# A conv, Mamba and mixture-of-experts layer on 8 cores: the Mamba output projection moves out of the residual stream into the sums that read it, and the program's order is rewritten

## The chip, the cores and the metric

The kernel runs on the 8 cores of one Trainium2 chip. The 32 clips of the batch are split, 4 to a core, all cores run the same program, and nothing is exchanged between them. The metric is the device time of the slowest core, in microseconds (us). Engines are named as in the profile: PE is TensorE's matmul side and PEld its weight loads, DVE is VectorE, ACT is ScalarE, POOL is GpSimd, SP is SyncE, which here only issues DMAs.

## The reference, cut to what matters

```python
def _L0_attn_ref(hidden_states, ...):          # a Mamba block forward, one backward
    ...
            y = ys.transpose(1, 0, 2) + x * D
            y = y * jax.nn.silu(z)
            return y @ out_w.T                 # [.., 128] -> [.., 64], the output projection
        ...
        return (fwd + bwd) * 0.5
def _L0_ffn_ref(x, gate_w, gate_b, W1, b1, W2, b2):   # 8 experts, the best 2 of them weighted
    ...
    h = _L0_tok_ref(x, ...)                    # depthwise conv, norm over the clip, PReLU
    h = h + _L0_attn_ref(_layernorm(h, axis=-1), ...)
    h = h + _L0_ffn_ref(_layernorm(h, axis=-1), ...)
    return h
```

Everything is float32. A clip has 375 tokens of 64 channels. The state space scan has 128 inner channels with 16 states each, in both directions.

## The kernel before

Each core has 4 clips. A clip and a direction make a *unit*, so there are 8 units (n = 0 to 7), and each unit's scan is done in 4 *steps*, 32 steps in all, numbered 0 to 31. For a step, PE replicates the drive `du` over the states ("du" job, into `ps_du`, two slots), ACT makes the decays (`dec`), DVE multiplies the drive with B (two halves, into `ps_b`) and scans it (two halves, `states`), and POOL weights the states with C. Small products on PE are called *jobs*. They rotate through 3 PSUM banks (`ps_job`) in the order of one list: a job may start only when the job three places ahead of it has been taken out of its bank by ACT or DVE. A float32 product on PE shows in the trace as two passes, so "x12" in a matmul row is 6 products.

The order on every engine is written out in tables. `BEFORE` lists what runs ahead of the steps, `BESIDE` what runs beside each step (for DVE beside each of four points in a step), `AFTER` what follows them; `GATING_AT` spreads the 16 small gating operations of a clip over points. Engines run strictly in this order, and PE's list also fixes the bank of each job. SP's queue writes B and C (`bc`) and `delta` of each unit to DRAM and reads them back replicated (`bcrep`, `drep`).

Names that come up: `sum n` adds up unit n's weighted states on PE (skip term and 16 products of 32 columns each); `gate n` multiplies the sum with silu(z) on DVE, into the buffer `yz`; `out c` sums on PE, for clip c, the stream `h` (through an identity) and the two projected directions, and `add c` on ACT copies that back to `h`; `ecen c` centres the new `h` over channels and `evar c` gives its variance, from which ACT and DVE make the normed `eun`; `logit c` is the gate's product; `hid c, e` is the first layer of expert e (375 columns), with GELU on ACT; `exp c, p` is the second layer for a pair of experts, 6 products with 125 columns of `hidden` as weights and 64 moving columns each (`last exp` for the last clip); `prod` weights them on DVE; `cwt c` transposes the gate weights; `base c` (for clips 2 and 3 `late base`) adds bias and residual `h` in token rows, after which DVE writes `result`. The `last sum` operations end the last clip on DVE. `warm` and `late warm` are products whose result nobody reads. `spread` makes the decays of unit 0 without the trip through DRAM.

## Time and profile before

| | us |
|---|---|
| median of 3 runs (lowest to highest) | 274.71 (274.53 to 275.15) |
| the profiled execution's own time | 273.95 |
| its span, first to last instruction, slowest core (core 7) | 272.1 |
| spans of the 8 cores | 265.4 to 272.1 |
| PE busy, share of the span | 209.6 (77%) |
| DVE busy | 206.6 (76%) |
| ACT busy | 160.6 (59%) |
| POOL busy | 145.2 (53%) |

The span is that of the slowest core. The own time of the execution is 1.85 us longer than the span, which lies around the first and the last instruction. Busy shares are means over stages with different limits: the program has a head (to about 38 us on core 7), 32 scan steps, and a tail after the last scan (from 231 us).

### The profile page before, as it was taken

To read this page: it belongs to the slowest core of one execution; us is meant where nothing else is said; L and a number is where in the kernel's file an instruction comes from. 1 tells how busy PE (TensorE), PEld (TensorE's weight loads), DVE (VectorE), ACT (ScalarE), POOL (GpSimd) and SP (SyncE) were. 2 spreads that over 40 slices of the span, in tenths; PEclk is the share of its full clock that TensorE was granted. 3 is DMA by queue.
4 is the path that set the end of the run, shared out by engine and by line. 5 is a ranking of instruction groups with operands and counts; after the bars stand their busy time and mean duration, and the time that the engine had idled before them with its cause. 6 is when DMAs were issued, how large, how long until landed. Compare 5 with 4: busy or idle time off the path is not lost.

```text
span 272.1 us, 2932 instructions; the slowest of 8 cores (265.4 to 272.1 us)
## 1 busy us (share of the span) xinstructions
PE 209.6 (77%) x864; PEld 123.2 (45%) x864; DVE 206.6 (76%) x286; ACT 160.6 (59%) x287; POOL 145.2 (53%) x66
## 2 busy tenths in 40 slices
PE   0898576461978985696667995997885999999994
PEld 0764142120425422233213635844443957577783
DVE  0536578987999799999999599999999379304232
ACT  2227739639881889779956595672966045152720
POOL 0500000289998759995959977597654096004000
PEclk9999968868697999586597996599999558996895
DMA  6600294880679470189367469038000000000000
GB/s 126 173 0 0 49 220 97 161 228 27 157 140 198 96 132 14 56 179 205 73 126 172 112 123 207 11 81 158 0 4 1 0 0 17 0 0 2 0 14 14
DMA packets 17215, 22.97 MB, mean 84 GB/s; under 512 B 2276, under 2 KB 16208, under 8 KB 17200
## 3 DMA queue, kind: packets, MB, share of 16 engines
q1 hardware_dynamic: 16912, 22.63, 39.1%
q10 hardware_dynamic: 288, 0.16, 0.3%
q8 instruction: 7, 0.11, 0.2%
q14 instruction: 8, 0.07, 0.1%
HBM read 20.48 MB, written 2.30 MB: 84 GB/s over the span
## 4 chain that ended last, share of the span: by engine, by line
PE 38%; DVE 19%; DMA 15%; issue 14%; ACT 7%; POOL 4%; SPq 2%; DVEq 0%; ACTq 0%; POOLq 0%
PE ps_job L524 29%; DVE states L1094 8%; PE ps_b L524 5%; DVE ps_b L1080 5%; DMA delta_scratch<-delta 5%; DMA bcrep<-bc_scratch 4%; PE ps_du L524 4%; ACT dec L869 3%; DMA w_average<-in_average 2%; DMA bc_scratch<-bc 2%; DMA drep<-delta_scratch 2%; ACT L736 1%; POOL states L1173 1%; SPq L490 1%; SPq L478 1%
## 5 line engine op out<-in xcount | busy, mean ns | idle before, releaser
L1173 POOL TENSOR_TENSOR states<-states,bcrep 128x1500 f32<-128x1500 f32 (+1 forms) x32 | 105.7, 3319 | 19.6 <-DVE states L1094 19.6
L1094 DVE TENSOR_TENSOR_SCAN states<-dec,ps_b 128x750 f32<-128x750 f32 x64 | 107.1, 1700 | 3.4 <-ACT dec L814 1.9
L869 ACT ACTIVATE dec<-drep,decay 128x374 f32<-128x374 f32 x112 | 57.7, 593 | 11.5 <-DVE states L1094 6.3
L1080 DVE TENSOR_TENSOR ps_b<-ps_du,bcrep 128x750 f32<-128x750 f32 x64 | 58.0, 934 | 4.7 <-PE ps_du L524 4.4
L524 PE MATMUL ps_du<-du,w_sel_d 128*128 128x375 f32 x64 | 32.8, 615 | 18.2 <-DVE ps_b L1080 13.0
L742 ACT ACTIVATE hidden<-ps_job,w_cols 128x375 f32<-128x375 f32 x32 | 18.2, 574 | 35.1 <-PE ps_job L524 34.7
L524 PE MATMUL ps_job<-eun,w_w 128*128 128x375 f32 x64 | 31.6, 629 | 4.6 <-ACT bc L742 2.0
L524 PE MATMUL ps_job<-w_w,hidden 128*125 128x64 f32 x144 | 27.7, 360 | 7.1 <-DVE x_or_prod L976 4.0
L524 PEld LDWEIGHTS ps_job<-w_w,hidden 128*125 128x125 f32 x144 | 27.9, 282 | 9.4 <-issue 5.8
L736 ACT ACT_TABLE_LOAD x22 | 28.2, 1283 | 3.4 <-DVE states L1094 1.5
L1147 POOL TENSOR_TENSOR series<-exp_part,series 128x750 f32<-128x750 f32 x3 | 5.4, 1806 | 43.1 <-ACT series L798 43.1
L524 PEld LDWEIGHTS ps_du<-du,w_sel_d 128*128 128x128 f32 x64 | 13.0, 231 | 33.2 <-issue 27.9
L1142 POOL TENSOR_TENSOR x_or_prod<-x_or_prod 125x768 f32<-125x768 f32 (+2 forms) x9 | 10.2, 1134 | 27.9 <-DVE x_or_prod L976 27.5
L524 PE MATMUL ps_job<-states,w_sum_n 128*32 128x375 f32 x256 | 21.9, 481 | 1.3 <-POOL states L1173 1.2
L524 PEld LDWEIGHTS ps_job<-eun,w_w 128*128 128x128 f32 x64 | 14.8, 250 | 16.4 <-issue 10.0
L524 PE MATMUL ps_b<-w_average 128*128 128x128 f32 x34 | 8.5, 425 | 7.8 <-DMA w_average<-in_average 7.8
L524 PEld LDWEIGHTS ps_job<-states,w_sum_n 128*32 128x32 f32 x256 | 7.5, 109 | 15.1 <-issue 11.0
L976 DVE TENSOR_TENSOR x_or_prod<-ps_job,weight 125x384 f32<-125x384 f32 x12 | 6.6, 550 | 9.9 <-PE ps_job L524 9.9
L524 PE MATMUL ps_job<-un,w_conv_rep 128*128 128x375 f32 x32 | 11.4, 500 | 3.4 <-DVE yz L1105 2.3
L524 PE MATMUL ps_job<-xs,w_wbc 128*32 128x375 f32 x16 | 7.5, 567 | 7.1 <-ACT bc L742 5.5
L899 DVE SCALAR_TENSOR_TENSOR h<-x_or_prod,w_cols,h 128x375 f32<-128x375 f32 x8 | 5.7, 708 | 7.4 <-ACT h L757 7.2
L524 PEld LDWEIGHTS ps_b<-w_average 128*128 128x128 f32 x34 | 7.3, 313 | 8.6 <-DMA w_average<-in_average 7.8
(127 smaller groups left out, 268.1 us busy)
## 6 DMA issues: line engine op xcount, KB each, us to landing
bcrep<-bc_scratch SPq DMA_DIRECT2D x28, 375.0 KB, 7.2
drep<-delta_scratch SPq DMA_DIRECT2D x28, 187.5 KB, 4.5
bcrep<-bc_scratch SPq DMA_DIRECT2D x8, 187.5 KB, 4.9
delta_scratch<-delta SPq DMA_DIRECT2D x3, 375.0 KB, 2.6
x_or_prod<-in_x SPq DMA_DIRECT2D x2, 375.0 KB, 6.2
w_w<-in_w SPq DMA_DIRECT2D x1, 512.0 KB, 5.2
delta_scratch<-delta SPq DMA_DIRECT2D x2, 187.5 KB, 8.5
out<-result SPq DMA_DIRECT2D x4, 93.8 KB
```

The costliest lines, as they stand in the source:

```text
L478: sp.dma_start(drep[ND * k:ND * k + ND, n % 2], dl_dram[:, n].rearrange("(g d) t -> d g t", g=DG))\
L524: return pe.matmul(*args, skip_group_check=True, **kw)
L736: act.preload_act_table_set(name)
L742: act.activation(to, bank(job)[0:rows, 0:columns], func, **kw).then_inc(taken(job), 1)
L869: ins = act.activation(dec[:, step % DEC_SLOTS, k * T + 1:k * T + T], drep[:, n % 2, g, seg(r)], ACT.Exp, scale=decay[:, 1, at:at + 1])
L899: v.scalar_tensor_tensor(h[:, n], x[:, n, parity, at:at + T], col("tok_w", tap), h[:, n], ALU.mult, ALU.add).then_inc(tap_added[n], 1)
L976: ins = v.tensor_tensor(prod[:, experts], outputs[0:CT, 0:PAIR * CHUNKS * CH].rearrange("p (e c n) -> p e c n", e=PAIR, c=CHUNKS), weight[ ...
L1080: v.tensor_tensor(ps_b[:, part].rearrange("p (a b) -> p a b", b=T), ps_du[:, step % 2, 0:T].unsqueeze(1).to_broadcast([P, NG // 2, T]), bc ...
L1094: v.tensor_tensor_scan(states[:, step % ST_SLOTS].rearrange(flat)[:, part][:, order], dec[:, step % DEC_SLOTS, r + i * half:r + i * half + ...
L1142: g.tensor_tensor(prod[:, 0:half], prod[:, 0:half], prod[:, half:2 * half], ALU.add).then_inc(gathered, 1)
L1147: g.tensor_tensor(series[:, at], exp_part[:, at], series[:, at], ALU.subtract).then_inc(series_ready, 1)
L1173: g.tensor_tensor(states[:, step % ST_SLOTS, part], states[:, step % ST_SLOTS, part], bcrep[:, n % 2, 1, part], ALU.mult)\
```

## The change

1. `out` and `add` are gone. `gate n` writes over `sz` of its own unit instead of the two-slot `yz`, and no longer waits for `out` of the clip ahead. `ecen c` is now one sum of three products: the centred `h`, and both directions through `wo_centered`, the output weights centred over channels and halved. These weights are made once on chip by a new job `woc` (two products on PE, one copy on ACT) from a new input `wot`, which is one more DMA on SP's queue in the head. `h` keeps the value ahead of the block, so every `base c` adds the two projected directions itself: 6 more products of 64 moving columns.
2. Warm-up products. Head: 5 entries instead of 17; each entry is now 4 products of 32 weight columns each, side by side, with 128 moving columns. The 5 `late warm` are gone. Seven new entries of 4 products with 384 moving columns stand in PE's list between the jobs. Six write into the slot of the next du in the list (du 3, 7, 15, 18, 24 and 30) and wait, as that du does, until the drive of the step that used the slot is done; the seventh writes into the bank of `exp 2, 3`, right ahead of it.
3. The du replications are entries of PE's table now, where before each stood at the head of the step ahead of it. All tables are written anew, for PE, ACT, DVE and POOL, and so is `GATING_AT`.

```diff
-                elif kind == "out":
-                    rows = slice(CH * (n % 2), CH * (n % 2) + CH)
-                    mm(to[rows, 0:T], w["ident"][rows, rows], h[rows, n // 2], start=True, stop=False)
-                    pe.wait_ge(wo_halved, 1)
+                elif kind == "woc":
+                    for r in range(2):
+                        m = mm(to[:, P * r:P * r + P], w["wot"][:, r], w["twin"][0:CH, 0], start=True, stop=True)
+                    m.then_inc(job_ready, 1)
+                elif kind == "ecen":
+                    mm(to[:, 0:T], w["twin"][:, n % 2], h[:, n // 2], start=True, stop=False)
                     for r in range(2):
                         wait_taken(pe, ("sum", 2 * n + r))
-                        m = mm(to[rows, 0:T], w["wo"][:, r], yz[:, r], start=False, stop=(r == 1))
+                        m = mm(to[:, 0:T], wo_centered[:, r], sz[:, 2 * n + r], start=False, stop=(r == 1))
                     m.then_inc(job_ready, 1)
...
+            def keep_warm(entry):
+
+                kind, n = WARMED[entry]
+                if kind == "du":
+                    wait(pe, drive_ready, 2 * (n - 1))
+                    to = ps_du[:, n % 2]
+                else:
+                    wait(pe, job_taken[n % BANKS], n // BANKS)
+                    to = ps_job[:, n % BANKS]
+                if entry[0] == "warm" and entry[1] < EARLY_WARMS:
+                    wait_loaded(pe, "average")
+                    moving = w["average"][:]
+                else:
+                    wait_loaded(pe, "sel_d")
+                    moving = w["sel_d"][:, 0:3].rearrange("p a b -> p (a b)")
+                for t in range(0, P, WARM_COLUMNS):
+                    columns = slice(t, t + WARM_COLUMNS)
+                    mm(to[columns, 0:moving.shape[1]], w["average"][:, columns], moving, start=True, stop=True)
...
+                pe.wait_ge(wo_halved, 1)
                 for ch in range(CHUNKS):
-                    m = mm(to[0:CT, CH * ch:CH * ch + CH], h[rows, n // 2, ch:T:CHUNKS], w["ident"][rows, rows],
-                           start=False, stop=(ch == CHUNKS - 1))
+                    columns = to[0:CT, CH * ch:CH * ch + CH]
+                    mm(columns, h[rows, n // 2, ch:T:CHUNKS], w["ident"][rows, rows], start=False, stop=False)
+                    for r in range(2):
+                        m = mm(columns, sz[:, 2 * n + r, ch:T:CHUNKS], w["wo"][:, r], start=False, stop=(ch == CHUNKS - 1 and r == 1))
...
-                if 0 < step < STEPS - 1:
-                    replicate_du(step + 1)
...
-                if c:
-                    wait_job(v, ("out", c - 1))
-                v.tensor_tensor(yz[:, r], bank(("sum", n))[:, 0:T], sz[:, n], ALU.mult).then_inc(taken(("sum", n)), 1)
+                v.tensor_tensor(sz[:, n], bank(("sum", n))[:, 0:T], sz[:, n], ALU.mult).then_inc(taken(("sum", n)), 1)
```

**The head on PE.** From the first product to the first projection of clip 0; `ps_b<-w_average` and `ps_du<-w_average` are the warm-up products, the products with `mean_var`, `dev`, `h` and `sq` are the norm's chain, `w_conv_rep` the projections `x`. Before:

```order
L524 MATMUL ps_b<-w_average 128x128 x3
L524 MATMUL ps_job<-w_dtw,w_xdt 128x128 x2
L524 MATMUL ps_b<-w_average 128x128 x6
L524 MATMUL ps_job<-mean_var,w_average 128x1
L524 MATMUL ps_b<-w_average 128x128
L524 MATMUL ps_job<-dev,w_average 128x1
L524 MATMUL ps_b<-w_average 128x128 x5
L524 MATMUL ps_job<-h,w_twin 64x377 x4
L524 MATMUL ps_b<-w_average 128x128 x2
L524 MATMUL ps_job<-sq,w_average 128x377 x2
L524 MATMUL ps_job<-un,w_conv_rep 128x375 x8
```

After, on the same engine and from the same place:

```order
L541 MATMUL ps_du<-w_average 32x128 x8
L541 MATMUL ps_job<-w_dtw,w_xdt 128x128 x2
L541 MATMUL ps_du<-w_average 32x128 x8
L541 MATMUL ps_job<-mean_var,w_average 128x1
L541 MATMUL ps_job<-dev,w_average 128x1
L541 MATMUL ps_job<-h,w_twin 64x377 x4
L541 MATMUL ps_job<-sq,w_average 128x377
L541 MATMUL ps_du<-w_average 32x128 x4
L541 MATMUL ps_job<-sq,w_average 128x377
L541 MATMUL ps_job<-un,w_conv_rep 128x375 x4
L541 MATMUL ps_job<-xs,w_wbc 32x375
L541 MATMUL ps_job<-un,w_conv_rep 128x375 x4
```

The warm-up products between `dev` and `h` are gone, four narrow ones stand between the two variances, and the B and C product of unit 0 (`w_wbc`) has moved ahead of the second half of the projections.

**DVE from step 29 to step 31.** `ps_b<-ps_du,bcrep` is half a step's drive, `states<-dec,ps_b` half a scan, `yz` (now `sz`) the gate of unit 6, `x_or_prod<-ps_job,weight` a `prod` of clip 1, `eun` the norm of clip 2. Before:

```order
L1080 TENSOR_TENSOR ps_b<-ps_du,bcrep 128x750
L976 TENSOR_TENSOR x_or_prod<-ps_job,weight 125x384
L1080 TENSOR_TENSOR ps_b<-ps_du,bcrep 128x750
L1094 SCALAR_TENSOR_TENSOR states<-dec,ps_b 128x750
L961 TENSOR_TENSOR eun<-cen,ps_job 128x375
L1094 SCALAR_TENSOR_TENSOR states<-dec,ps_b 128x750
L1080 TENSOR_TENSOR ps_b<-ps_du,bcrep 128x750
L1105 TENSOR_TENSOR yz<-ps_job,sz 128x375
L976 TENSOR_TENSOR x_or_prod<-ps_job,weight 125x384 x2
L1080 TENSOR_TENSOR ps_b<-ps_du,bcrep 128x750
L976 TENSOR_TENSOR x_or_prod<-ps_job,weight 125x384
```

After:

```order
L1115 TENSOR_TENSOR ps_b<-ps_du,bcrep 128x750
L1011 TENSOR_TENSOR x_or_prod<-ps_job,weight 125x384
L1138 TENSOR_TENSOR sz<-ps_job,sz 128x375
L996 TENSOR_TENSOR eun<-cen,ps_job 128x375
L1129 SCALAR_TENSOR_TENSOR states<-dec,ps_b 128x750 x2
L1011 TENSOR_TENSOR x_or_prod<-ps_job,weight 125x384
L1115 TENSOR_TENSOR ps_b<-ps_du,bcrep 128x750 x2
L1129 SCALAR_TENSOR_TENSOR states<-dec,ps_b 128x750
L1011 TENSOR_TENSOR x_or_prod<-ps_job,weight 125x384
```

The gate of unit 6 and `eun` of clip 2 have moved from behind half a scan and a drive to ahead of the scans of step 29, and the three `prod` that stood between the two drives of step 30 and behind them now stand one scan apart.

**The tail on PE.** From the sum of unit 7 to the residual sum of clip 2 (`late base 2`, in `ps_du`). Before:

```order
L524 MATMUL ps_job<-states,w_sum_n 32x375 x16
L524 MATMUL ps_job<-w_ident,weight 24x125
L524 MATMUL ps_job<-h,w_ident 64x375
L524 MATMUL ps_job<-yz,w_wo 64x375 x2
L524 MATMUL ps_du<-w_average 128x128
L524 MATMUL ps_job<-h,w_twin 128x375
L524 MATMUL ps_job<-w_w,hidden 125x64 x6
L524 MATMUL ps_job<-sq,w_average 128x375
L524 MATMUL ps_du<-w_average 128x128
L524 MATMUL ps_job<-w_w,hidden 125x64 x6
L524 MATMUL ps_du<-w_b,weight_t 125x192
L524 MATMUL ps_du<-w_ident,h 125x64 x3
```

After:

```order
L541 MATMUL ps_job<-h,w_twin 128x375
L541 MATMUL ps_job<-sz,wo_centered 128x375 x2
L541 MATMUL ps_job<-w_w,hidden 125x64 x6
L541 MATMUL ps_job<-sq,w_average 128x375
L541 MATMUL ps_du<-w_b,weight_t 125x192
L541 MATMUL ps_du<-w_ident,h 125x64
L541 MATMUL ps_du<-w_wo,sz 125x64 x2
L541 MATMUL ps_du<-w_ident,h 125x64
L541 MATMUL ps_du<-w_wo,sz 125x64 x2
```

The three products of `out 3` and two late warm-ups are gone ahead of the variance and two products have joined `ecen 3`. The residual sum has grown from 4 products to 10 (the last pair of rows stands there a third time), and it has moved ahead of the last expert pair of clip 2; between the two stands the one warm-up entry of the tail.

## Rows read from the trace of the kernel before

**Rows 1.** Span and mean granted clock of three cores.

```profile
core 1: 265.4 us, clock 0.865
...
core 6: 266.3 us, clock 0.844
core 7: 272.1 us, clock 0.836
```

**Rows 2.** Stretches of core 7: length, busy time (instructions) per engine, PEclk, DMA share, GB/s.

```profile
66.07:210.00 143.93, 112.06 (x492) 57.96 (x493) 138.78 (x156) 104.30 (x187) 114.84 (x42) 0.85 0.52 108
...
209.99:227.06 17.07, 16.55 (x53) 12.34 (x53) 11.00 (x18) 5.08 (x8) 9.55 (x5) 0.50 0.02 7
...
247.54:254.36 6.82, 6.82 (x17) 4.41 (x18) 2.38 (x13) 1.72 (x3) 2.70 (x3) 0.50 0.00 0
...
264.60:268.20 3.60, 3.51 (x14) 2.76 (x13) 0.66 (x3) 0.00 (x0) 0.00 (x0) 0.50 0.00 0
```

**Rows 3.** DVE on core 7: start, us, instruction, idle before it and its releaser.

```profile
41.38 3.32 DVE L1094 TENSOR_TENSOR_SCAN states<-dec,ps_b 128x750 f32<-128x750 f32 x2 [1.94 <-ACT dec L814]
...
59.22 1.79 DVE L1080 TENSOR_TENSOR ps_b<-ps_du,bcrep 128x750 f32<-128x750 f32 x2 [1.30 <-PE ps_du L524]
...
66.07 0.55 DVE L932 TENSOR_TENSOR un<-cen,ps_job 128x377 f32<-128x377 f32 x1 [1.83 <-ACT ps_job L781]
...
95.22 3.33 DVE L1094 TENSOR_TENSOR_SCAN states<-dec,ps_b 128x750 f32<-128x750 f32 x2 [1.46 <-ACT dec L869]
...
154.03 0.95 DVE L1080 TENSOR_TENSOR ps_b<-ps_du,bcrep 128x750 f32<-128x750 f32 x1 [3.09 <-PE ps_du L524]
...
214.02 0.56 DVE L976 TENSOR_TENSOR x_or_prod<-ps_job,weight 125x384 f32<-125x384 f32 x1 [2.47 <-PE ps_job L524]
```

**Rows 4.** Head and first steps on core 7: the same columns, PE, POOL, DVE.

```profile
14.62 2.48 PE L524 MATMUL ps_b<-w_average 128*128 128x128 f32 x10
22.62 5.31 PE L524 MATMUL ps_job<-un,w_conv_rep 128*128 128x375 f32 x16 [1.14 <-DVE un L932]
64.94 10.00 POOL L1173 TENSOR_TENSOR states<-states,bcrep 128x1500 f32<-128x1500 f32 x3
81.72 0.52 DVE L1105 TENSOR_TENSOR yz<-ps_job,sz 128x375 f32<-128x375 f32 x1
```

**Rows 5.** The same warm-up products of the head on core 6.

```profile
13.34 1.36 PE L524 MATMUL ps_b<-w_average 128*128 128x128 f32 x10
```

**Rows 6.** PE around the experts of clip 1, core 7.

```profile
208.32 2.38 PE L524 MATMUL ps_job<-w_w,hidden 128*125 128x64 f32 x12 [2.53 <-DVE eun L961]
211.23 5.27 PE L524 MATMUL ps_job<-w_w,hidden 128*125 128x64 f32 x24 [0.53 <-DVE yz L1105]
```

**Rows 7.** Residual sums and an expert pair on PE, core 7.

```profile
222.48 1.52 PE L524 MATMUL ps_job<-w_ident,h 64*125 64x64 f32 x6
243.83 2.17 PE L524 MATMUL ps_job<-w_w,hidden 128*125 128x64 f32 x12
266.59 1.52 PE L524 MATMUL ps_du<-w_ident,h 64*125 64x64 f32 x6
```

**Rows 8.** From the last gate to `ecen 3`, core 7.

```profile
237.44 0.84 PE L524 MATMUL ps_job<-h,w_ident 64*64 64x375 f32 x2
238.21 1.48 PE L524 MATMUL ps_job<-yz,w_wo 128*64 128x375 f32 x4
239.72 0.48 ACT L826 ACTIVATE h<-ps_job 64x375 f32<-64x375 f32 x1 [1.91 <-PE ps_job L524]
240.25 0.90 PE L524 MATMUL ps_job<-h,w_twin 128*128 128x375 f32 x2
```

**Rows 9.** Products of 32 weight columns each, side by side: one unit's sum.

```profile
234.57 2.74 PE L524 MATMUL ps_job<-states,w_sum_n 128*32 128x375 f32 x32
```

**Rows 10.** Expert products of the last clip on ACT, core 7 (their pace is PE's).

```profile
250.63 0.57 ACT L742 ACTIVATE hidden<-ps_job,w_cols 128x375 f32<-128x375 f32 x1 [4.42 <-PE ps_job L524]
251.88 0.57 ACT L742 ACTIVATE hidden<-ps_job,w_cols 128x375 f32<-128x375 f32 x1 [0.68 <-PE ps_job L524]
```

More of the change, by code:

```diff
@@ new lines @@
+        30: [('hid', 2, 1), ('base', 1), ('hid', 2, 2), ('hid', 2, 3), ('hid', 2, 4), ('hid', 2, 5), ('exp', 2, 0),
+            ('hid', 2, 6), ('exp', 2, 1), ('sum', 7), ('hid', 2, 7), ('cwt', 2), ('ecen', 3), ('exp', 2, 2), ('evar', 3),
+            ('late base', 2)],
+        31: [('warm', 1002), ('exp', 2, 3), ('hid', 3, 0), ('logit', 3), ('hid', 3, 1), ('hid', 3, 2), ('hid', 3, 3),
+            ('last exp', 0), ('hid', 3, 4), ('hid', 3, 5), ('last exp', 1), ('hid', 3, 6), ('hid', 3, 7), ('cwt', 3),
+            ('last exp', 2), ('last exp', 3), ('late base', 3)],
@@ L197 @@
 BELOW_ALL = 3e38
-JOB_KINDS = {"mean", "gvar", "cen", "var", "wdt", "x", "z", "dt", "bc", "spread", "out", "ecen", "evar", "logit", "cwt", "hid",
+JOB_KINDS = {"mean", "gvar", "cen", "var", "wdt", "x", "z", "dt", "bc", "spread", "woc", "ecen", "evar", "logit", "cwt", "hid",
              "exp", "base", "sum"}
@@ L203, with warmed @@
 NUMBER = {job: i for i, job in enumerate(e for e in ORDER if e[0] in JOB_KINDS)}
+def warmed(order):
+    targets, next_du, next_job = {}, None, None
+    for entry in reversed(order):
+        if entry[0] == "du":
+            next_du = entry
+        elif entry[0] in JOB_KINDS:
+            next_job = ("job", NUMBER[entry])
+        elif "warm" in entry[0]:
+            targets[entry] = next_du or next_job
+    return targets
+WARMED = warmed(ORDER)
 def clip_and_direction(n):
@@ L821, in beside @@
                     take(entry, bc[:, n % 2])
-                elif kind == "add":
-                    job = ("out", n)
-                    rows = slice(CH * (n % 2), CH * (n % 2) + CH)
-                    wait_job(act, job)
-                    act.activation(h[rows, n // 2], bank(job)[rows, 0:T], ACT.Copy).then_inc(taken(job), 1)
                 elif kind == "half wo":
@@ L829, in beside @@
                     act.activation(w["wo"][:], w["wo"][:], ACT.Copy, scale=0.5).then_inc(wo_halved, 1)
+                elif kind == "woc":
+                    take(entry, wo_centered[:].rearrange("p a b -> p (a b)"), ACT.Copy, scale=0.5)
                 elif kind == "ecen":
```

194 lines of the change are left out of this document (96 added, 98 removed), and 4 rows, old and new, of the table BESIDE.

## The prediction, made before the changed kernel ran

> **What bounds the kernel now.** I read the cores first. The same program takes 265.4 us on core 1 and 272.1 us on core 7, whose mean granted clock is lower, 0.836 against 0.865 [rows 1]; core 6 has 0.844 and takes 266.3. So a few us of this kernel hang on where TensorE's clock falls, and the slowest core sets the time. I follow core 7.
>
> Then the busy time by stretches [rows 2]. From 66 to 210 us DVE is busy 138.78 of 143.93 us: the scans are DVE's, and only 5.15 us of idle can be won there. From 210 us PE is busy 16.55 of 17.07 us and then nearly always, while DVE idles more and more: the last 60 us are PE's, both beside the last two steps and behind them. In that stretch the clock stands at half (0.50, the 1.2 GHz level) three times, 17.07, 6.82 and 3.60 us long.
>
> Last the waits. The reader is to see in DVE's rows where it stood idle and who ended it [rows 3], since these are the only places where an earlier PE or ACT gives anything before 210 us; behind that every pass taken from or put on PE counts.
>
> **The change part by part.** All terms are against core 7 of the profiled execution.
>
> *First steps.* DVE waits 1.94 us for the decays of step 0, 1.30 us for du 3, 1.83 us for the variance of clip 2 [rows 3]. The new tables put the PReLU of the second pair and a du into the first wait, the delta of unit 1 and its du earlier, and on ACT the variance right behind the decays of step 4. At most 5.1 us. A bound takes most of it away: gate 0 moves half a scan ahead, but needs the sum of unit 0, and that needs POOL's fourth weighting; three of them run from 64.94 to 74.94, the sum takes 2.74 us [rows 9] and its skip product some 0.8, so the gate cannot come before about 78.5 where it came at 81.72 [rows 4]. Behind it a half scan (1.65) where there was none, so step 7 begins 1.5 us earlier if POOL stays as it is, and up to 2 us more if POOL gets its delta operations sooner, as the earlier du allows. I take -2.5, between -1.5 and -5.1.
>
> *Head.* 34 warm-up passes of full width become 40 narrow ones, four at a time, and none is left between `dev` and `h`. What they did is seen where the same ten passes take 1.36 us on core 6 [rows 5] and 2.48 us on core 7 [rows 4]: on core 6 the clock had risen by 13.3 us, on core 7 it had not. Without them the centring and variance products surely run at the lower level on all cores, and perhaps the 16 passes of the projections, 5.31 us here [rows 4], up to twice that. Against it, the B and C product is four places earlier. I put the cost at 0 inside the -2.5, since DVE's gain there is cut by POOL anyway and has 2.6 us of slack; the bad case is a rival. `woc` (two products and a copy of 256 columns) and one more load lie beside a PE and a queue that wait for other things; I cost them nothing, and 1 us if PE were not waiting there.
>
> *Middle.* The wait of 1.46 us for decays at 95.22 comes from ACT's long block of x and z, which waits for the bank that gate 0 empties; with the gate earlier it goes: -1.4. The 3.09 us at 154.03 [rows 3] are du 20 behind eight `hid` and `out 1`. `out 1` is gone, and du 20 now stands one `hid` ahead; but du 19 stands behind two `hid` that themselves wait for gate 3, which may cost half a us: -2.6. Warm-up entries here stand where PE waits for DVE's drives; one has 8 passes of 32 weight columns. By the unit's sum, 32 passes in 2.74 us [rows 9], four side by side take 0.34 us at full clock, so an entry 0.7 us, at half clock 1.4. Behind each stands a du, or jobs and then a du, for which DVE waits next; each has over 3 us of scans as cover. Cost 0, bound +1 for all if two of six meet a late du.
>
> *Experts of clip 1.* The 12 passes at 208.32 waited for `eun`, the 24 at 211.23 for the gate of unit 6 [rows 6]. Both DVE operations are now ahead of step 29's scans. `eun` comes 0.7 us earlier, and the 0.5 us between the pieces goes: -1.0 (-1.2 to 0). That DVE no longer stands 2.47 us [rows 3] is worth nothing at the end, since PE is behind.
>
> *Residual sums.* Each has 12 more passes with 125 weight columns and 64 moving. The same shape: 0.253 us per pass in `base 1` at half clock and again in the last one, 1.52 us for six [rows 7]; 0.18 in an expert pair at full clock, 2.17 us for twelve [rows 7]. `base 1` lies in the half-clock stretch: +3.0. `base 2` at full clock: +2.2. The last one, after which only three DVE additions come, at half clock: +3.0 (2.2 at full). `base 0` lies in DVE's part, 0.
>
> *Out and ecen of clip 3.* From 237.44 to 240.25 PE does `out 3`, a late warm-up and waits for ACT's copy [rows 8]: 2.8 us go, with some 0.6 for two late warm-ups ahead of them. Two products of 375 columns join `ecen 3`, 1.25 us by the four passes in 1.48 [rows 8]. -2.2. Between the variance and the last clip's experts one warm-up entry (+0.7) replaces two late ones (-0.6): +0.1.
>
> Sum: -2.5 - 1.4 - 2.6 - 1.0 + 3.0 + 2.2 + 3.0 - 2.2 + 0.1 = -1.4 us. The profiled execution's own time is 273.95, so 272.55; the median of the runs lies 0.76 above that execution, so I predict 273.3.
>
> The largest positive terms rest on the price of a pass with 125 weight columns and 64 moving, for which the trace has 0.18 to 0.25 us. The Trainium skill, TensorE: Matmul & The Clock Gate, LDWEIGHTS (loading the stationary operand), makes a load take its columns divided by 1.2 GHz, here 104 ns. If such a load were all that a pass costs, 36 passes would be 3.7 us in place of 8.2 and the sum -5.9. The rows have this shape at about twice the rule, and they decide.
>
> **The rivals.**
>
> *Slower: the clock stays down in the tail.* The clock fell at 247.54, after a stretch of expert pairs and a residual sum, with PE busy all the time [rows 2]. The change lengthens just this stretch by 12 such passes and takes the late warm-ups out. If it falls one expert pair earlier and rises later, `base 2` and a pair cost 12 x 0.07 and 12 x 0.04 more (a pair's pass at half clock is 0.22, 24 in 5.27 [rows 6]), 1.4 us, and four more `hid` run at half clock. Those are seen at 1.25 us each, 250.63 to 251.88 [rows 10], where four passes at full clock are 0.63 (16 passes in 5.31 [rows 4]): 2.5 us. Together +3.9: 277.2. It decides for slower once more than 2 us of it come true, three `hid`. Against it: the one tail warm-up entry stands right there.
>
> *Faster: the warm-up entries hold the clock.* One stands ahead of the variance of clip 2, before the 17.07 us at half clock. If that stretch ran at full clock, seven products of 375 columns would save 0.62 us each, 4.4 us: 268.9. For it: the entries stand before stretches where the clock fell. Against it: an entry is 0.7 us, and the clock fell there with PE called busy, so idleness was not its cause.
>
> *Slower: a cold head.* If the 16 projection passes run at the lower level, they cost up to 5.3 us, of which the 2.6 us of slack hide half: 276.0. It decides from 3.3 us on. The Trainium skill, the same page, Why this matters for your kernels, says that idle gaps between bursts of matmuls bring the lower clock back; by that rule the gap left between `dev` and `h` is the risk. The trace bears this out so far as core 7's ten passes show the lower level though warm-ups ran.
>
> *No change.* The gains before 210 us are lost again to new waits behind gates and warm-up waits (POOL's weighting, du 18 behind `sum 3`): half of 6.5 us lost gives 276.5, a fifth lost gives 274.6, no change.
>
> **How the numbers follow.** Forecast 0.37, slower by the tail clock 0.25, faster by the clock 0.17, cold head 0.11, no change 0.10. A measurement of this kernel can tell about 0.2% from no change, here 0.55 us, so faster is below 274.2. The forecast's own range is 271.8 to 275.0; of its 0.37 I count 0.30 faster, 0.04 same, 0.03 slower. With 0.17 of the clock case and 0.02 of a warm head: faster 0.49. Same: 0.04 and 0.09 of the no-change case, 0.13. Slower 0.38. The range leaves out a tenth on each side: from 268.9, the clock case's time, to 277.8, just over the tail's.
>
> **What would show it right or wrong.** In the changed profile, on a core with core 7's clock: DVE's waits at steps 4, 9 and 20 gone or under 0.6 us; the last scan ended by about 222 us in place of 231; the 18 passes of 64 columns in the last residual sum about 4.5 us long, where 6 took 1.52; from the last scan to the end longer than now by 7 us or more. The clock's three stretches at half rate would be about as long as now; if they are shorter, the second rival, if the one around 250 us is longer, the first. A first scan later than 41.4 us means a cold head. The prediction is wrong if the time moves by over 3 us, which only the clock or a stall that I did not see can do.

## The result and the profile after

| | before | changed |
|---|---|---|
| median (lowest to highest), us | 274.93 (274.53 to 278.43) | 289.11 (288.44 to 289.83) |
| ratio, 95% interval | | 1.0496 [1.0449, 1.0543] |
| the profiled execution's own time, us | 273.95 | 288.44 |
| its slowest core's span, us | 272.1 | 286.6 |
| PE busy in it, us | 209.6 | 234.7 |

The change is 5% slower, 14 us, where I forecast 273.3 and at most 277.8. In some executions part of the cores hold a lower clock than the rest; the medians and ranges here and below count these executions, the ratios leave them out.

The cores first, as in [rows 1]:

```profile
core 0: 286.3 us, clock 0.802
...
core 4: 286.6 us, clock 0.749
...
die 0 (median of its cores): 284.2 us, clock 0.802
die 1 (median of its cores): 284.5 us, clock 0.760
```

All cores are longer, so it is no matter of one core. I follow core 0, whose records show full rate and half rate alone. Of all cores it has the most half rate in the tail. Its busy time in the stretches that answer to [rows 2]: length, busy time (instructions) of PE, PEld, DVE, ACT, POOL, granted clock, DMA share, GB/s.

```profile
66.07:210.00 143.93, 117.53 (x528) 59.48 (x528) 135.65 (x154) 106.62 (x187) 118.04 (x44) 0.82 0.52 107
213.87:234.35 20.48, 20.48 (x63) 14.70 (x63) 14.34 (x30) 5.71 (x9) 11.80 (x6) 0.50 0.02 5
251.42:268.49 17.07, 17.07 (x59) 12.13 (x58) 4.52 (x20) 5.76 (x9) 3.39 (x3) 0.50 0.02 6
275.31:282.21 6.90, 6.90 (x26) 5.58 (x25) 1.94 (x4) 0.00 (x0) 0.00 (x0) 0.50 0.00 0
```

Up to 210 us PE has 5.5 us more to do, and DVE is busy 3 us less in the same time. Behind that the clock's half-rate stretches (0.50, the 1.2 GHz level) are 20.48, 17.07 and 6.90 us long, where core 7 had 17.07, 6.82 and 3.60; PE does not idle in them. From `logit 2` to PE's end (the marks of the next table) the 8 cores stand at half rate for 29.0 to 40.5 us, 40.5 on core 0; before it was 11.9 to 21.1 us.

To see where the 14 us arise I cut each core's run at two marks, the first pass of `logit 1` and of `logit 2` (`w_gate_w,eun` in PE's rows), and at the end of PE's last product. A mark tells when PE comes to a job, which also depends on the job's place in PE's list, so what counts is what is still late at a later mark. Medians over the 8 cores of one profiled execution each, in us:

| kernel | logit 1 at | logit 1 to 2 | logit 2 to PE's end |
|---|---|---|---|
| before | 170.4 | 44.8 | 49.8 |
| changed | 169.7 | 48.1 | 63.2 |
| short_bases | 169.0 | 44.8 | 50.8 |
| algebra_only | 169.8 | 46.8 | 57.6 |
| order_only | 172.3 | 44.9 | 51.7 |
| no_mid_warms | 165.3 | 48.8 | 59.7 |
| base_0_short | 169.7 | 44.6 | 63.2 |
| old_head | 166.4 | 47.9 | 61.0 |
| dense_bases | 168.4 | 47.1 | 56.5 |
| fill_base_2 | 168.4 | 47.8 | 62.9 |
| mixed_1 | 165.9 | 47.0 | 49.5 |
| mixed_2 | 167.9 | 46.2 | 49.5 |
| mixed_3 | 164.6 | 48.0 | 53.0 |
| mixed_1_warms | 171.6 | 43.8 | 49.6 |

So of the loss nothing lies ahead of `logit 1`, but nothing is won there either, 3.3 us lie between the marks and 13.4 behind the second. DVE's rows say the same of the first part: the scan of step 23 ends at 175.1 us in the median, before at 175.3. The last scan ends at 226.6 us, before at 229.1; I had asked for 9 us of gain there.

The first part in DVE's rows, as in [rows 3]: start, us, instruction, idle before it and its releaser, core 0 of the changed kernel.

```profile
37.73 0.16 DVE L944 TENSOR_TENSOR dev<-ps_job,mean_var 128x1 f32<-128x1 f32 x1 [2.38 <-PE ps_job L541]
...
44.82 3.31 DVE L1129 TENSOR_TENSOR_SCAN states<-dec,ps_b 128x750 f32<-128x750 f32 x2
...
61.59 1.79 DVE L1115 TENSOR_TENSOR ps_b<-ps_du,bcrep 128x750 f32<-128x750 f32 x2 [3.64 <-PE ps_du L541]
...
81.16 1.72 DVE L1129 TENSOR_TENSOR_SCAN states<-dec,ps_b 128x750 f32<-128x750 f32 x1 [2.15 <-PE ps_job L541]
...
189.44 0.95 DVE L1115 TENSOR_TENSOR ps_b<-ps_du,bcrep 128x750 f32<-128x750 f32 x1 [2.01 <-PE ps_du L541]
...
209.77 0.55 DVE L1138 TENSOR_TENSOR sz<-ps_job,sz 128x375 f32<-128x375 f32 x1 [2.69 <-PE ps_job L541]
```

The waits at steps 9 and 20 are gone, as forecast. Others stand in their place: for the mean of clip 1 in the head (2.38), du 3 (3.64, was 1.30), `sum 0` (2.15), du 26 (2.01) and `sum 6` (2.69). The first scan comes at 44.82 where it came at 41.38. It was not a cold head that did this: the 16 passes of clip 0's projections take 2.75 and 2.79 us, at full rate as before (5.31 in one piece, [rows 4]).

```profile
22.60 2.75 PE L541 MATMUL ps_job<-un,w_conv_rep 128*128 128x375 f32 x8
...
26.63 2.79 PE L541 MATMUL ps_job<-un,w_conv_rep 128*128 128x375 f32 x8
```

The second part begins at the residual sum of clip 0, which I had costed at nothing. PE, core 0 of the changed kernel:

```profile
182.22 0.59 PE L541 MATMUL ps_job<-w_b,weight_t 24*125 24x192 f32 x2
182.74 0.55 PE L541 MATMUL ps_job<-w_ident,h 64*125 64x64 f32 x2
183.22 0.89 PE L541 MATMUL ps_job<-w_wo,sz 128*125 128x64 f32 x4
184.05 0.56 PE L541 MATMUL ps_job<-w_ident,h 64*125 64x64 f32 x2
...
186.59 1.56 PE L541 MATMUL ps_job<-eun,w_w 128*128 128x375 f32 x2
187.95 1.46 PE L541 MATMUL ps_du<-du,w_sel_d 128*128 128x375 f32 x2
```

From 182.22 to 186.59 PE does this sum; behind it stands du 26, and DVE waits for it until 189.44. The sums of clips 1, 2 and 3, and the first product behind each of the first two (columns as above):

```profile
223.18 1.00 PE L541 MATMUL ps_job<-w_b,weight_t 24*125 24x192 f32 x2
...
228.88 1.56 PE L541 MATMUL ps_job<-eun,w_w 128*128 128x375 f32 x2
...
247.97 0.58 PE L541 MATMUL ps_du<-w_b,weight_t 24*125 24x192 f32 x2
248.48 0.55 PE L541 MATMUL ps_du<-w_ident,h 64*125 64x64 f32 x2
...
252.68 1.51 PE L541 MATMUL ps_job<-w_sel_d,w_average 128*32 128x384 f32 x8
...
276.30 1.00 PE L541 MATMUL ps_du<-w_b,weight_t 24*125 24x192 f32 x2
277.23 0.68 PE L541 MATMUL ps_du<-w_ident,h 64*125 64x64 f32 x2
277.84 1.10 PE L541 MATMUL ps_du<-w_wo,sz 128*125 128x64 f32 x4
...
281.11 1.10 PE L541 MATMUL ps_du<-w_wo,sz 128*125 128x64 f32 x4
```

The 18 passes of the last one take 4.98 us (277.23 to 282.21), where I had asked for "about 4.5" and six took 1.52 [rows 7].

### The profile page after: what moved, and what is told of

Its sections match the earlier page's. It is cut to its first block, busy times and chain, and to the rows that moved or that the text cites. A ratio compares the mean times of both kernels' runs of the same rounds, so it can differ in the third digit from the quotient of the medians.

```text
span 286.6 us, 3130 instructions; the slowest of 8 cores (282.7 to 286.6 us)
## 1 busy us (share of the span) xinstructions
PE 234.7 (82%) x960; PEld 134.3 (47%) x960; DVE 205.3 (72%) x286; ACT 164.6 (57%) x288; POOL 145.3 (51%) x66
## 4 chain that ended last, share of the span: by engine, by line
PE 56%; DVE 18%; issue 13%; POOL 6%; ACT 4%; DMA 2%; DVEq 0%; POOLq 0%
PE ps_job L541 43%; PE ps_du L541 10%; DVE states L1129 7%; DVE ps_b L1115 5%; POOL states L1206 4%; PE ps_b L541 3%; DMA x_or_prod<-in_x 2%; ACT dec L852 2%; DVE h L934 1%; DVE x_or_prod L1011 1%; POOL delta L1184 1%; POOL series L1180 1%; DVE sz L1138 1%; POOL series L1187 1%; DVE result L1035 0%
## 5 line engine op out<-in xcount | busy, mean ns | idle before, releaser
L1206 POOL TENSOR_TENSOR states<-states,bcrep 128x1500 f32<-128x1500 f32 (+1 forms) x32 | 106.0, 3325 | 30.7 <-DVE states L1129 30.7
L541 PE MATMUL ps_du<-du,w_sel_d 128*128 128x375 f32 x64 | 35.7, 661 | 15.6 <-DVE ps_b L1115 11.5
L541 PE MATMUL ps_job<-eun,w_w 128*128 128x375 f32 x64 | 34.4, 671 | 1.8 <-DVE sz L1138 1.1
L541 PEld LDWEIGHTS ps_du<-du,w_sel_d 128*128 128x128 f32 x64 | 15.2, 256 | 29.7 <-issue 28.1
L541 PE MATMUL ps_job<-states,w_sum_n 128*32 128x375 f32 x256 | 27.3, 577 | 2.1 <-POOL states L1206 2.1
L541 PEld LDWEIGHTS ps_job<-eun,w_w 128*128 128x128 f32 x64 | 15.8, 267 | 13.9 <-issue 11.7
L541 PEld LDWEIGHTS ps_job<-states,w_sum_n 128*32 128x32 f32 x256 | 8.5, 127 | 20.0 <-issue 14.5
L541 PE MATMUL ps_job<-h,w_twin 128*64 128x377 f32 (+1 forms) x24 | 8.4, 649 | 4.6 <-DVE h L963 2.6
L541 PE MATMUL ps_du<-w_sel_d,w_average 128*32 128x384 f32 x48 | 7.6, 720 | 5.5 <-DVE ps_b L1115 5.5
L541 PE MATMUL ps_job<-un,w_wz 128*128 128x375 f32 x16 | 8.6, 640 | 3.6 <-DVE un L967 3.6
(133 smaller groups left out, 287.9 us busy)
```

Of the source, the lines that this page charges most:

```text
L541: return pe.matmul(*args, skip_group_check=True, **kw)
L1206: g.tensor_tensor(states[:, step % ST_SLOTS, part], states[:, step % ST_SLOTS, part], bcrep[:, n % 2, 1, part], ALU.mult)\
```

## The experiments

### Which half of the change: short_bases, algebra_only, order_only, no_mid_warms

**short_bases** leaves the added products of all residual sums out:

```diff
-                    mm(columns, h[rows, n // 2, ch:T:CHUNKS], w["ident"][rows, rows], start=False, stop=False)
-                    for r in range(2):
-                        m = mm(columns, sz[:, 2 * n + r, ch:T:CHUNKS], w["wo"][:, r], start=False, stop=(ch == CHUNKS - 1 and r == 1))
+                    m = mm(columns, h[rows, n // 2, ch:T:CHUNKS], w["ident"][rows, rows], start=False, stop=(ch == CHUNKS - 1))
```

> The changed kernel with the six added products of every residual sum left out (so the projected directions are missing from the result). Work theory: the 36 added passes of the three residual sums in PE's part cost what the traces show for them, 5.7 us less 2.4, 4.7 less 1.7 and 5.8 less 2.4, together 9.7, and nothing else: 279.4. Clock theory: the passes of 64 columns also keep the clock down behind them, and without them the half-rate stretches of the tail shrink to those of before: 274 to 276. Order theory (new waits and the new order are the loss): over 283.

Measured: 275.97 (271.32 to 277.48), ratio to before 0.997 [0.9898, 1.0043]. Without these products the whole loss is gone: 0.053 of 274.7 us, 14.4 us. Between the marks 3.3 us go, behind `logit 2` 12.4. The time is the clock theory's and far under the work theory's 279.4, but this does not yet decide for the clock: the work theory left out the sum of clip 0, which base_0_short below finds to be worth those 3.3 us, and with it comes to 276.

The trace tells the direct price in the tail from what follows. PE, core 0 of short_bases:

```profile
222.22 0.82 PE L541 MATMUL ps_job<-w_b,weight_t 24*125 24x192 f32 x2
...
224.14 0.90 PE L541 MATMUL ps_job<-eun,w_w 128*128 128x375 f32 x2
...
241.45 0.58 PE L541 MATMUL ps_du<-w_b,weight_t 24*125 24x192 f32 x2
...
243.13 1.49 PE L541 MATMUL ps_job<-w_sel_d,w_average 128*32 128x384 f32 x8
...
264.97 1.00 PE L541 MATMUL ps_du<-w_b,weight_t 24*125 24x192 f32 x2
265.90 1.52 PE L541 MATMUL ps_du<-w_ident,h 64*125 64x64 f32 x6
```

The three sums take 1.92, 1.68 and 2.45 us; in the changed kernel 5.70, 4.71 and 5.91. That is 10.3 us. From `logit 2` to PE's end core 0 takes 64.4 against 50.5 us, so 3.6 us more remain, for which the clock is the likely cause: the stretches at half rate are 24.2 us long here (10.24 + 10.24 + 3.73 to PE's end), and 44.5 in the changed kernel. Over the 8 cores the median of the three sums together is 15.6 us against 5.9, so 9.7 of the 12.4 us in the tail are their direct price and 2.7 remain.

**algebra_only** has the changed sums, `woc` and `ecen`, with the tables, head and late warm-ups of before (the tables' difference from those of before, in short):

```diff
-    pe: ... ('out', c) ...              act: ... ('add', c) ...
+    pe: BEFORE has ('woc',) behind ('mean', 1); ('du', s + 1) heads step s
+    act: BEFORE has ('woc',) behind ('softplus', 1)
```

> The changed algebra (centred output weights, no out and no add, residual sums of ten products) in the tables of the kernel before, with its head, its late warm-ups and du at the step heads. Work theory: 274.9 + 9.7 for the residual sums - 2.2 for out 3 = about 282. Clock theory: the same sums stand in the tail, so the clock stays down as well: 284 to 287. Order theory: the tables are those of before, so 275 to 278.

Measured: 286.34 (284.32 to 287.7), ratio 1.0447 [1.0373, 1.0521]: 12 us, in the clock theory's range. With 3.3 us for the sum of clip 0 the work theory's 282 comes to 285, so this run does not tell the two apart. The order theory, by which the loss comes from the new tables, is out.

**order_only** is the other half, the new tables and warm-up entries with the algebra of before (in short, against the changed kernel):

```diff
+    pe: ('out', 0) ahead of ('dt', 6), ('out', 1) of ('hid', 0, 7), ('out', 2) of ('hid', 1, 6), ('out', 3) of ('exp', 2, 2)
+    act: ('add', c) ahead of ('ecen', c) or the hid before it
-    ('woc',) on both; residual sums and yz as before
```

> The new tables and warm-up entries with the algebra of before (out 0 to 3 and add 0 to 3 put in ahead of ecen, short residual sums). Work theory: 289.1 - 9.7 + up to 1.5 = 279.4 to 281. Clock theory by the 64-column passes: 275 to 277. Order theory: 285 to 289.

Measured: 278.42 (273.92 to 279.0), without an interval, beside 274.49 (272.62 to 278.46) for before. The fastest of its four runs, 273.92, lies amid the runs of the kernel before, so a loss is not shown; nor is the forecast gain there. In the profiled execution, one of 278.46 us, the median core takes 271.5 us, before 268.5, and the last scan ends at 225.9. The order theory's 285 to 289 is out here too.

**no_mid_warms** takes the seven entries between the jobs out:

```diff
-    3: [('warm', 1000), ('bc', 2), ...      4: [('du', 6), ('warm', 1005)], ...
+    3: [('bc', 2), ...                      4: [('du', 6)], ...
```

> The changed kernel without its seven warm-up entries between the jobs (the five of the head stay). If the entries are a pure cost: the one in the tail 1.45 us and the one ahead of du 30 its 2.0 us of waiting and 1.5 of passes, 284 to 286. If they hold the clock up: 290 to 293. If they lie beside waits and do nothing: 289.

Measured: 286.77 (280.37 to 287.9), ratio 1.029 [1.0192, 1.0388], the changed kernel 1.0496. They cost some 2%. Without them `logit 1` comes 4.4 us earlier, but only a part of that is time won in DVE's steps: the scan of step 23 ends at 173.3 us where it ended at 175.1, and PE, which is there sooner, then waits for DVE.

```profile
168.49 1.91 PE L527 MATMUL ps_job<-w_w,hidden 128*125 128x64 f32 x8 [2.65 <-DVE sz L1124]
```

This is core 2. The rest is lost at the entry of step 29 and in the tail. In the changed kernel PE, core 0, comes to the entry ahead of the variance of clip 2 before DVE has made the drive that it waits for; it waits 2.00 us and then takes 1.51 us at half rate, with the variance and `sum 6` behind it:

```profile
201.45 1.51 PE L541 MATMUL ps_du<-w_sel_d,w_average 128*32 128x384 f32 x8 [2.00 <-DVE ps_b L1115]
```

The tail is 3.5 us shorter, of which the entry itself is 1.51. The median core takes 278.2 us, in the changed kernel 284.5. The rival that the entries hold the clock is out.

### Single steps: base_0_short, old_head, dense_bases

**base_0_short**: as short_bases, for clip 0 alone.

```diff
+                    if n == 0:
+                        m = mm(columns, h[rows, n // 2, ch:T:CHUNKS], w["ident"][rows, rows], start=False, stop=(ch == CHUNKS - 1))
+                        continue
```

> The changed kernel with only the residual sum of clip 0 short (its six added products left out, so clip 0's result lacks the projected directions). By the prediction this sum lies in DVE's part and costs nothing: the same time as the changed kernel, about 289. By the new theory, that PE is the bound from step 24 on, its passes push everything behind them back: logit 2 comes 3 to 3.5 us earlier and the time is 285 to 286.

Measured: 284.59 (283.53 to 285.69), ratio 1.0356 [1.0268, 1.0444]. The interval lies just under that of the changed kernel, [1.0449, 1.0543], and the difference is 3.8 us. `logit 1` is where it was, the stretch to `logit 2` falls from 48.1 to 44.6, and the tail stays at 63.2. PE on its core 0:

```profile
183.93 1.24 PE L541 MATMUL ps_job<-w_ident,h 64*125 64x64 f32 x6
185.10 0.90 PE L541 MATMUL ps_job<-eun,w_w 128*128 128x375 f32 x2
185.83 0.79 PE L541 MATMUL ps_du<-du,w_sel_d 128*128 128x375 f32 x2
188.42 1.52 PE L541 MATMUL ps_job<-eun,w_w 128*128 128x375 f32 x2 [1.80 <-DVE sz L1141]
```

du 26 comes 2 us earlier, and PE waits for DVE again instead of DVE for PE. My step "`base 0` lies in DVE's part, 0" was 3 to 3.5 us wrong.

**old_head**: the changed kernel with `BEFORE` of the kernel before on PE, ACT and DVE, plus `woc`. So it takes back the order of the head as well as its warm-ups.

```diff
-    'pe': [('warm', 2), ('warm', 4), ('wdt',), ('warm', 0), ...
+    'pe': [('full warm', 0), ('full warm', 1), ('full warm', 2), ('wdt',), ('full warm', 3), ...
```

> The changed kernel with the head of before on PE, ACT and DVE (17 full warm-ups, the old order up to the first step; woc stays). Cold head theory: DVE waits 2.4 to 3.2 us for the mean of clip 1 and the du behind it, the first scan comes at 41.4 again in place of 44.8, and 1 to 3 us of that reach the end: 286 to 288. If it is hidden behind POOL and the later waits for PE: 289.

Measured: 287.15 (285.25 to 287.8), ratio 1.0441 [1.0352, 1.053]; its interval overlaps that of the changed kernel, so the times do not tell them apart. The trace shows the step. On core 1 the first scan comes at 42.70,

```profile
37.27 0.16 DVE L941 TENSOR_TENSOR dev<-ps_job,mean_var 128x1 f32<-128x1 f32 x1 [0.18 <-PE ps_job L530]
...
42.70 3.31 DVE L1126 TENSOR_TENSOR_SCAN states<-dec,ps_b 128x750 f32<-128x750 f32 x2
```

(medians over the cores: 40.8, in the changed kernel 44.5), the median `logit 1` at 166.4, 3.3 us ahead, and the scan of step 23 ends 3.1 us ahead. The head does cost about 3 us in DVE's part. By the ratios 1.5 us of it reach the end, by the spans of the median core 4.9 us (279.6 against 284.5), so how much does stays open. The cause is the order, as the projections ran at full rate: in the changed kernel DVE takes the mean of clip 1 ahead of `delta 1` and waits 2.38 us for it, since its product stands behind du 0 and du 1, which wait for DVE; here DVE makes `delta 1` meanwhile and waits 0.18.

**dense_bases** puts other passes in the place of the added ones:

```diff
+                for k in range(4):
+                    mm(to[:, 0:T], w["twin"][:, 0], h[:, 0], start=True, stop=True)
                 mm(to[0:CT, 0:CHUNKS * CH], weight_t[:], w["b2"][:], start=True, stop=False)
```

> The changed kernel with the 12 added passes of 64 columns in each residual sum replaced by 8 passes of 375 columns whose result is overwritten (the projected directions are missing from the result). At full clock they take 2.5 us where the 12 passes take 2.9, at half clock 5.0 where those take 3.3. If passes of 64 columns pull the clock down, no stretch of half rate lies behind the sums of clips 1 and 2 beyond those of the kernel with short sums, the last exps run at full rate, and the time is 275 + 4 x 2.5 + at most 3 = 285 to 288. If it is any added PE work that shifts or lengthens the stretches, half-rate stretches cover two or three of the sums: 290 to 293.

Measured: 285.96 (280.03 to 287.67), without an interval; in the profiled execution cores 4 and 5 stand at 0.81 of the full clock, in place of 1.00, from 116 us on (see the last section). Of the other six, core 0 from the fall of the clock to PE's end (columns as in [rows 2]):

```profile
211.29:221.53 10.24, 10.24 (x33) 7.69 (x33) 9.28 (x14) 2.50 (x4) 5.99 (x3) 0.50 0.00 1
221.53:268.36 46.83, 46.52 (x230) 33.57 (x229) 15.86 (x48) 16.83 (x27) 9.14 (x7) 1.00 0.02 5
```

Full rate for 46.8 us up to PE's end, and the same on cores 1 and 2. Cores 3, 6 and 7 fall to half rate twice more before PE's end, for 6.83 and 3.41 us. The first of the two on core 3:

```profile
245.96:252.79 6.83, 6.83 (x19) 4.76 (x19) 2.94 (x14) 1.83 (x4) 3.39 (x3) 0.50 0.00 0
```

The 24 passes of 375 columns in the tail take 24 x 0.31 = 7.5 us, yet from `logit 2` to PE's end it is 53.5 us on core 0 and 50.5 in short_bases: 4.5 us came back. Over the six cores the median is 55.0 against 50.8, so 3.3 us came back. The added passes of 64 columns, some 8 to 9 us at full rate (three times 4.71 less 1.68 is 9.1), cost 12.4, and 13.9 on core 0. Half rate in the tail stands over 6.6 to 16.0 us on these six cores, over 15.6 to 25.5 in short_bases and over 30.2 to 40.5 on the four cores of the changed kernel that have no other value than 1.00 and 0.50. So the kind of pass matters to the clock here, beyond the time that PE is busy; by what mechanism, no run shows.

### Can the clock be bought, and what is best: fill_base_2, mixed_1 to mixed_3, mixed_1_warms

**fill_base_2** is the loop of dense_bases for clip 2 alone, on top of the changed kernel.

```diff
+                if n == 2:
+                    for k in range(4):
+                        mm(to[:, 0:T], w["twin"][:, 0], h[:, 0], start=True, stop=True)
```

> The changed kernel with 8 more passes of 375 columns, whose result is overwritten, ahead of the residual sum of clip 2. They take 2.5 us at full clock. If full-width passes hold the clock up behind them, the half-rate stretch of 17 us from 251 on shrinks, and hid and exps behind it win 3 to 5 us: 286.5 to 289. If they do nothing for the clock: 291.5 or more.

Measured: 291.69 (286.29 to 293.75), ratio 1.0638 [1.0521, 1.0756]. This does not set it apart from the changed kernel, [1.0449, 1.0543]: the four runs spread wide, and the two shortest, 286.29 and 289.86, lie around the changed kernel's 288.44 to 289.83, so neither gain nor loss is shown. In the trace the stretch at half rate from about 250 us on is 10.24 to 13.65 us long, in the changed kernel 13.65 to 17.07, and the tail is 62.9 us against 63.2: the 2.5 us of passes are given back, and no more.

**mixed_1** takes the algebra and head of before, the new tables without the seven entries, and a tail in which PE finds work while ACT copies:

```diff
-            ('hid', 2, 6), ('exp', 2, 1), ('sum', 7), ('hid', 2, 7), ('cwt', 2), ('ecen', 3), ('exp', 2, 2), ('evar', 3), ('late base', 2)],
+            ('hid', 2, 6), ('exp', 2, 1), ('sum', 7), ('hid', 2, 7), ('cwt', 2), ('out', 3), ('exp', 2, 2), ('ecen', 3), ('late base', 2), ('evar', 3)],
```

> The algebra of before (out and add, short residual sums), the head of before, the new tables on all engines without the seven warm-up entries between the jobs, and in the tail exp 2,2 between out 3 and ecen 3 and the residual sum of clip 2 between ecen 3 and evar 3, so that PE waits for no copy. If the new order is sound and its losses are the head (3 us), the entries (5 us in the changed kernel) and the sums, this is 268 to 272, below both kernels. If the new order is no better than the old: 274 to 276.

Measured: 271.44 (270.32 to 273.25), ratio 0.9896 [0.9821, 0.9971]: about 1% faster than the kernel before, and faster than the changed one. The tail on PE, core 0, answers to [rows 8]:

```profile
234.74 0.84 PE L527 MATMUL ps_job<-h,w_ident 64*64 64x375 f32 x2
235.51 1.48 PE L527 MATMUL ps_job<-yz,w_wo 128*64 128x375 f32 x4
236.92 2.27 PE L527 MATMUL ps_job<-w_w,hidden 128*125 128x64 f32 x12
239.03 0.85 PE L527 MATMUL ps_job<-h,w_twin 128*128 128x375 f32 x2
```

An expert pair covers the copy on which `ecen 3` waits. The tail as a whole is only 0.3 us shorter than before; `logit 2` comes 2.4 us earlier (212.8 against 215.2), and there lies the gain. Which of the new tables gives it was not tried one by one.

**mixed_1_warms** puts the seven entries back, where the changed kernel has them.

> The first mixed kernel with the seven warm-up entries between the jobs put back where the changed kernel has them. If they cost what they did in the changed kernel: 3 to 5 us over mixed_1, 274 to 276.5. If they were harmful only together with the longer residual sums: 271 to 272. If they hold the clock where it matters: below 271.

Measured: 276.87 (275.5 to 279.86), beside 275.72 for before; no interval, and not side by side with mixed_1. The median of the runs does not tell what the entries cost. In the profiled execution cores 0, 1, 6 and 7 stand at 0.81 of the full clock for much of the time from 27 to 189 us, and they take 269.9 to 273.7 us. The four cores without that value have `logit 1` at 168.4 us (165.9 in mixed_1) but `logit 2` at 212.6 (212.8), their scan of step 23 ends at 173.5 (174.5), and they take 263.0 to 269.2 us, mixed_1's eight 263.9 to 270.0. On them the seven entries cost nothing that reaches `logit 2` or the end; `logit 1` is late only because it stands behind an entry on PE's queue. PE and DVE on core 4:

```profile
196.69 0.85 PE L528 MATMUL ps_du<-w_sel_d,w_average 128*32 128x384 f32 x8
```

```profile
91.81 0.55 DVE L1128 TENSOR_TENSOR yz<-ps_job,sz 128x375 f32<-128x375 f32 x1 [2.31 <-PE ps_job L528]
```

The entry ahead of the variance of clip 2 waits for nothing here and takes 0.85 us. DVE waits 2.31 us for `sum 1` behind an entry, where mixed_1's core 0 waits 1.79 us for `sum 0` and 0.94 for `sum 1`. So the theory that fits is the second one: the entries did their harm together with the longer sums, where PE had no slack.

**mixed_2** moves du 3.

```diff
-        3: [('bc', 2), ('cen', 2), ('cen', 3), ('var', 2), ('bc', 3), ('var', 3), ('du', 3), ...
+        3: [('bc', 2), ('cen', 2), ('du', 3), ('cen', 3), ('var', 2), ('bc', 3), ('var', 3), ...
```

> The first mixed kernel with du 3 moved from behind var 3 to between cen 2 and cen 3 in PE's table. In it DVE waits 5.3 us for du 3 at step 3, where before it waited 1.3. If that wait is due to du 3's place in the queue it falls to 1 us or less, logit 2 comes 2 to 4 us earlier, and 1 to 3 us reach the end: 268.5 to 270.5. If POOL or a later wait takes it back: 271.4.

Measured: 273.73 (270.57 to 278.39), ratio 0.9922 [0.9869, 0.9974]: the same as mixed_1. DVE at that place, core 5 of mixed_1 and core 0 of mixed_2:

```profile
60.66 1.79 DVE L1102 TENSOR_TENSOR ps_b<-ps_du,bcrep 128x750 f32<-128x750 f32 x2 [5.33 <-PE ps_du L527]
```

```profile
63.69 0.55 DVE L954 TENSOR_TENSOR un<-cen,ps_job 128x377 f32<-128x377 f32 x1 [3.07 <-ACT ps_job L803]
```

The wait for du 3 is gone, and its place is taken by one for the variance of clip 2 (3.07) and a longer one for `sum 0` (78.37, 3.02). So du 3 was late because of its place, but it was not what bounds the first steps.

**mixed_3** breaks up the run of expert pairs of clip 1 (PE's table is shown; ACT takes `hid 2, 1` ahead of `exps 2`, and DVE one `prod` a half step earlier).

```diff
-            ('exp', 1, 1), ('exp', 1, 2), ('exp', 1, 3), ('logit', 2), ('du', 31), ('hid', 2, 0)], 30: [('hid', 2, 1), ('base', 1), ...
+            ('exp', 1, 1), ('hid', 2, 0), ('exp', 1, 2), ('hid', 2, 1), ('exp', 1, 3), ('du', 31), ('logit', 2), ('hid', 2, 2)], 30: [('base', 1), ...
```

> mixed_2 with the expert pairs 1, 2 and 3 of clip 1 not in one run of 36 passes of 64 columns but with hid 2,0 and hid 2,1 between them, du 31 ahead of logit 2, and hid 2,1 ahead of exps 2 on ACT; the same passes in another order. Clock theory (long runs of 64-column passes bring half rate): the stretch of 17 us at half rate around logit 2 gets shorter by a third or more, and the time is 2 to 4 us under mixed_2. If the order of the passes does not matter to the clock: the same as mixed_2, or 1 us slower through the banks.

Measured: 279.41 (275.83 to 280.0), ratio 1.0143 [1.0051, 1.0234], slower than mixed_2, and both theories missed. Seven of its cores take 50.6 to 53.0 us from `logit 2` to PE's end, and core 4 takes 47.1. The first half-rate stretch of the tail on core 4 and on core 5:

```profile
212.55:219.37 6.82, 5.99 (x14) 3.52 (x15) 6.68 (x15) 3.23 (x5) 6.03 (x4) 0.50 0.01 1
```

```profile
207.88:238.60 30.72, 29.44 (x108) 19.60 (x111) 16.99 (x33) 6.81 (x10) 11.82 (x6) 0.50 0.01 4
```

The same instructions in the same order, with 30.7 us at half rate on one core and 6.8 on the other. So the order of the passes does not by itself keep the clock up.

## Why the prediction was wrong

It failed in direction and size. In the stages of the table above I had forecast -6.5 us up to `logit 1`, -1.0 to `logit 2` and +6.1 behind it; measured -0.7, +3.3 and +13.4.

- **Residual sums, the largest part.** This is the step that sank the forecast: without the added products the loss is gone (short_bases). It failed in three ways. (a) "`base 0` lies in DVE's part, 0": it was 3 to 3.5 us (base_0_short). DVE was the busier engine there, but PE had no slack beside it: du 26 stood right behind the sum. (b) The size: 8.2 us for 36 passes measured 10.3 on core 0, 9.7 in the median. I took 0.18 us a pass for the sum of clip 2 from an expert pair; 18 passes take 3.85 us at full rate (182.74 to 186.59), 0.21 each, and at half rate 0.28, where I took 0.25. (c) What follows them, next point. The Trainium skill, TensorE: Matmul & The Clock Gate, LDWEIGHTS (loading the stationary operand), counts a load at its columns divided by 1.2 GHz, 104 ns for 125 columns. The trace has 0.21 us for such a pass as a whole, twice that, so a load by that rule is not all that it costs; the rows that I had preferred to it were themselves too cheap.
- **The clock in the tail.** The first rival's mechanism came true: the stretch near 250 us, 3.41 to 6.83 us long before, is 13.65 to 17.07 us long. Its price was forecast at 3.9; what remains in the tail beside the direct price is 3.6 us on core 0 and 2.7 in the median. It was set beside the forecast with 0.25 when it is a consequence of its largest term. (Its "four passes at full clock are 0.63" are two, by 16 in 5.31; the sum used the right saving.)
- **Out and ecen of clip 3, -2.2, and warm-ups in the tail, +0.1.** short_bases has these and no long sums, and its tail is 1.0 us longer than before. The warm-up entry takes 1.5 us at half rate (252.68), not 0.7. How the rest divides was not tried.
- **First steps, -2.5.** Failed: POOL was seen, but not that the head loses 3.4 us, nor that du 3 moves behind `var 3`. "A first scan later than 41.4 us means a cold head" was a false sign: it came at 44.82 with the projections at full rate, and the cause is DVE's wait for the mean of clip 1 (old_head). The Trainium skill, the same page, Why this matters for your kernels, warns of idle gaps between bursts. The trace agrees as far as this: without warm-ups ahead of the centring PE idles 2.64 us there on core 0 (to 16.32), and the clock rises at 19.3 to 22.7 us on the 8 cores, before at 12.5 to 19.4. That was still in time for the projections, so the cold head cost none of what I had priced.
- **Middle, -1.4 and -2.6, entries 0.** The two waits went, as forecast. What I costed at nothing took it back: of the 6.5 us of gain forecast up to step 23 DVE kept 0.2, 3.1 us go to the head (old_head) and 1.8 to the warm-up entries (no_mid_warms). In all the entries cost the changed kernel some 6 us, most of it behind step 23, where PE is the bound; the bound of +1 was the error. I asked only whether DVE would wait for the du behind an entry, not whether PE itself could spare the entry's wait and passes.
- **Experts of clip 1, -1.0.** The gate is early in DVE's order but waits 2.69 us for `sum 6`, behind an entry and du 30. No gain came of it: the stretch from `logit 1` to `logit 2` is 44.8 us in short_bases, as before.
- **The second rival** (entries hold the clock) is refuted; its sign was wrong.

The parts are not shares of one sum. Of the 16.0 us by which the median core is longer, the sums alone take back all when they go (268.4 us in short_bases, 268.5 before), the entries 6.3, the head 4.9: when PE has slack again, what else was put on its queue costs little. algebra_only is 10.0 us longer than before and order_only 3.0, each by one profiled execution, so about 3 us come only with both halves together. How much of the direct price of the sums is itself clock, and why the clock falls where it does, stays open.

## What to carry to other kernels

Where an engine is nearly always busy from some point on, every pass added behind that point is paid, also beside another engine that looks like the bound: find the next thing that the other engine takes from this queue. Here three wide products were traded for many of 64 columns, and that cost more than it saved, first in passes and then in clock. A filler product with a wait of its own blocks the queue behind it. Here seven of them cost about 6 us where the engine had no slack, and nothing that could be seen at the end where it had. And a mark on one engine's queue can move by 4 us without any time won or lost: look at the next mark too.
